# A gated graph network on one core: the order of the loads and of VectorE's work in the head, and fewer idle matmuls at the end

### What does this kernel compute?

```python
def gru(m, h):                      # w_ih, w_hh: 384 x 128
    i_r, i_z, i_n = split(m @ w_ih.T + b_ih)
    h_r, h_z, h_n = split(h @ w_hh.T + b_hh)
    r, z = sigmoid(i_r + h_r), sigmoid(i_z + h_z)
    n = tanh(i_n + r * h_n)
    return (1 - z) * n + z * h

A = (adj != 0)                      # adj: 32 x 256 x 256, x: 32 x 256 x 128
h = h0 = relu(layernorm(x))
for l in range(5):                  # weight: 5 x 128 x 128
    m = einsum('bnd,de->bne', h, weight[l])
    h = gru(einsum('bij,bid->bjd', A, m), h)
return x + h * mask
```

### What was edited?

The loads of w_ih and of the layers' weights are issued ahead of those of the second pair's features, and VectorE takes up w_ih and the layers before the second pair's statistics. VectorE instead of ScalarE copies the first layer's turned weight. The largest weight is found in two parts: w_ih and the layers first, w_hh later, with a matmul and a reduction of its own, and only the first layer's table is multiplied between the two. Pair 0's relu and halves are cut into three chunks and one. The table of layer 1 changes banks and is copied out by VectorE at the end of its head; its high half is made in step 3 and no longer in step 0, its low half later on GpSimd. VectorE makes the biases ahead of the second adjacency tile. Pair 3's relu comes in one piece before the gate of step 1. At the end of the kernel the runs of `keep_clock` go from 8 to 4 and from 2 to 1.

```diff
--- before.py
+++ after.py
@@ -27,7 +27,7 @@
 SHARED = 1
 LAST_SPLIT = STEPS - DIRECT - 1
 CONVERTED = 4 * GP + 1
-OUT_OF_BANK = (1, 4, 3)
+OUT_OF_BANK = (3, 4)
 HI_AT = (GP, 2 * GP + 1, 3 * GP + 1)
 LO_AT = (2 * GP - 1, 3 * GP - 1, 4 * GP - 1)
 SUM_AT = (19, 21, 23, 31)
@@ -121,9 +121,10 @@
         p_z2 = p_y
         p_n = [p_y, p_s]
 
-        p_v = [p_agg[1][:, 0:G3], p_z[:, 0:G3], p_y[:, 0:G3], p_s[:, 0:G3], p_in[:, 0:G3]]
+        p_v = [p_agg[1][:, 0:G3], p_s[:, 0:G3], p_y[:, 0:G3], p_z[:, 0:G3], p_in[:, 0:G3]]
         p_rows = p_y[:, G3:G3 + 70]
-        p_max = p_agg[0][:, 0:G3]
+        p_max = p_agg[0][:, 0:2 * D]
+        p_max_hh = p_r[:, 0:D]
 
 
         s_small_in = sem("small_in")
@@ -141,7 +142,11 @@
         s_pe_setup = sem("pe_setup")
         s_copied = sem("transposed_weights_copied")
         s_ih_copied = sem("transposed_w_ih_copied")
+        s_wl0_copied = sem("transposed_first_layer_copied")
+        s_x0_part = sem("h0_of_pair_0_three_chunks_ready")
+        s_h0hi_part = sem("h0_hi_of_pair_0_three_chunks_ready")
         s_v_copied = sem("v_out_of_bank")
+        s_v1_copied = sem("v1_out_of_bank")
         s_max = sem("weight_max_ready")
         s_whi = sem("weights_hi")
         s_weights = sem("weights_ready")
@@ -190,7 +195,11 @@
         block = ctx.enter_context(nc.Block())
 
 
-        IH, WL0, WL, HH, ROWS, MAX, V_0 = range(1, 8)
+        IH, WL0, WL, HH, ROWS, MAX, V_0, MAX_HH = range(1, 9)
+
+        def v_done(l):
+
+            return V_0 if l == 0 else MAX_HH + l
 
         def wait(eng, s, count):
 
@@ -329,9 +338,9 @@
                                  ).then_inc(s_out[w], 16)
 
             load_first_x(0)
-            load_first_x(1)
             sp.dma_start(ih_raw, w_ih.rearrange("(g f) e -> f g e", g=3)).then_inc(s_w_in[0], 16)
             sp.dma_start(w_raw, weight.rearrange("l d e -> d l e")).then_inc(s_w_in[2], 16)
+            load_first_x(1)
             sp.dma_start(hh_raw, w_hh.rearrange("(g f) e -> f g e", g=3)).then_inc(s_w_in[1], 16)
             load_first_x(2)
             sp.dma_start(adj_in[0][:, :, :], adj_v[0]).then_inc(s_adj_first, 16)
@@ -380,15 +389,20 @@
                 pe.wait_ge(s_small_in, 48)
                 nc.tensor.transpose(p_rows, rows[:, :], ident[0:70, 0:70]).then_inc(s_pe_setup, 1)
                 pe.wait_ge(s_max, 1)
-                for i in range(3):
+                for i in range(2):
                     t = nc.tensor.matmul(p_max[:, i * D:(i + 1) * D], w_max[:, i:i + 1].to_broadcast([128, 128]),
                                          ident_b[:, :], start=True, stop=True)
                 t.then_inc(s_pe_setup, 1)
                 pe.wait_ge(s_ih_copied, 1)
+                pe.wait_ge(s_wl0_copied, 1)
+                layer_weights(0)
+                pe.wait_ge(s_max, 2)
+                nc.tensor.matmul(p_max_hh, w_max[:, 2:3].to_broadcast([128, 128]), ident_b[:, :],
+                                 start=True, stop=True).then_inc(s_pe_setup, 1)
                 pe.wait_ge(s_copied, 1)
-                layer_weights(0)
+                layer_weights(1)
                 pe.wait_ge(s_copied, 2)
-                for l in range(1, L):
+                for l in range(2, L):
                     layer_weights(l)
                 aggregate(-1)
 
@@ -428,7 +442,7 @@
                     if o == k - 2 and i != SHARED:
                         last_state(i, o, c0, c1)
                         if i == SHARED + 1:
-                            keep_clock(2, p_in)
+                            keep_clock(1, p_in)
                 if real(k):
                     layer = k % GSTEPS // GP
                     pair = slot(k)
@@ -492,7 +506,7 @@
                         products(p_z2, 1, WT, (hi, lo), True, False, slice(N, COLS))
                         products(p_z2, 1, V, (ahi, alo), False, True, slice(N, COLS)).then_inc(s_pz, 1)
                         wait(pe, s_u, k + 2)
-                        keep_clock(8, p_in)
+                        keep_clock(4, p_in)
                         return
                     wait(pe, s_z, k)
                     products(p_z, 1, WT, (hi, lo), True, False)
@@ -509,15 +523,18 @@
             def layer_weights_hi(l):
 
                 if l in v_copy:
-                    act.wait_ge(s_v_copied, OUT_OF_BANK.index(l) + 1)
+                    if l == 1:
+                        act.wait_ge(s_v1_copied, 1)
+                    else:
+                        act.wait_ge(s_v_copied, OUT_OF_BANK.index(l) + 1)
                     nc.scalar.activation(VT[:, l, 0, :], v_copy[l][:, :], ACT.Copy).then_inc(s_whi, 1)
                     return
-                act.wait_ge(s_pe_setup, V_0 + l)
+                act.wait_ge(s_pe_setup, v_done(l))
                 nc.scalar.activation(VT[:, l, 0, :], p_v[l], ACT.Copy, scale=scales[:, 0:1]).then_inc(s_whi, 1)
 
             def out_of_bank(l):
 
-                act.wait_ge(s_pe_setup, V_0 + l)
+                act.wait_ge(s_pe_setup, v_done(l))
                 nc.scalar.activation(v_copy[l][:, :], p_v[l], ACT.Copy, scale=scales[:, 0:1]).then_inc(s_v_copied, 1)
 
             def relu(q, w, c):
@@ -555,12 +572,18 @@
                 act.dma_start(rows[0:64, :], mask_v).then_inc(s_small_in, 16)
                 act.dma_start(rows[64:67, :], b_ih.rearrange("(g f) -> g f", g=3)).then_inc(s_small_in, 16)
                 act.dma_start(rows[67:70, :], b_hh.rearrange("(g f) -> g f", g=3)).then_inc(s_small_in, 16)
-                first_state(0, 0, range(0, 4))
-                first_hi(0, 0)
-                act.wait_ge(s_pe_setup, WL0)
-                nc.scalar.activation(wlT[:, 0, :], p_in[:, 0:D], ACT.Copy).then_inc(s_copied, 1)
+                wait(act, s_shift, 1)
+                for c in range(3):
+                    t = relu(0, 0, c)
+                t.then_inc(s_x0_part, 1)
+                act.wait_ge(s_x0_part, 1)
+                nc.scalar.activation(hN[:, 0, 0, 0:3, :], h0[0][:, 0:3, :], ACT.Copy).then_inc(s_h0hi_part, 1)
+                first_state(0, 0, range(3, 4))
+                wait(act, s_x0, 1)
+                nc.scalar.activation(hN[:, 0, 0, 3:4, :], h0[0][:, 3:4, :], ACT.Copy).then_inc(s_h0hi, 1)
                 act.wait_ge(s_pe_setup, WL)
-                nc.scalar.activation(wlT[:, 1:L, :].rearrange("p l d -> p (l d)"), p_z[:, :], ACT.Copy
+                nc.scalar.activation(wlT[:, 1, :], p_z[:, 0:D], ACT.Copy).then_inc(s_copied, 1)
+                nc.scalar.activation(wlT[:, 2:L, :].rearrange("p l d -> p (l d)"), p_z[:, D:COLS], ACT.Copy
                                      ).then_inc(s_copied, 1)
                 first_state(1, 1, range(0, 4))
                 act.wait_ge(s_pe_setup, HH)
@@ -569,7 +592,7 @@
                 first_hi(1, 1)
                 act.wait_ge(s_scales, 2)
                 layer_weights_hi(0)
-                out_of_bank(1)
+                out_of_bank(3)
                 aggregated_hi(-1)
                 out_of_bank(4)
 
@@ -638,14 +661,11 @@
                 gate_r(0)
                 gate_z(0)
                 aggregated_hi(0)
-                out_of_bank(3)
-                layer_weights_hi(1)
-
-                act.wait_ge(s_v_copied, 3)
+
+                act.wait_ge(s_v1_copied, 1)
                 candidate(0, 0, slice(0, COLS))
-                first_state(3, 1, range(0, 2))
+                first_state(3, 1, range(0, 4))
                 gate_r(1)
-                first_state(3, 1, range(2, 4))
                 first_hi(3, 1)
                 gate_z(1)
                 aggregated_hi(1)
@@ -665,6 +685,8 @@
                         candidate(k - 1, i, cols)
                         if k == STEPS and i == 0:
                             last_gate(1)
+                if k == GP - 1:
+                    layer_weights_hi(1)
                 if p := prepared(k, 3):
                     first_hi(*p)
                 if real(k):
@@ -722,19 +744,20 @@
             def weight_scales():
 
                 dve.wait_ge(s_pe_setup, MAX)
-                chained(nc.vector.tensor_reduce(top[:, 0:3], p_max.rearrange("p (i c) -> p i c", i=3),
+                chained(nc.vector.tensor_reduce(top[:, 0:2], p_max.rearrange("p (i c) -> p i c", i=2),
                                                 AX.X, ALU.max))
                 mark(nc.vector.tensor_scalar(top[:, 0:1], top[:, 0:1], float(D), top[:, 1:2], ALU.mult, ALU.mult))
                 dve.wait_ge(s_x_in[2], 16)
                 chunk_statistics(2, 0, 0)
+                dve.wait_ge(s_pe_setup, MAX_HH)
+                mark(nc.vector.tensor_reduce(top[:, 2:3], p_max_hh, AX.X, ALU.max))
+                chunk_statistics(2, 0, 1)
                 settle()
                 mark(nc.vector.tensor_scalar(top[:, 3:4], top[:, 0:1], top[:, 2:3], 2.0 ** 100, ALU.max, ALU.min))
-                chunk_statistics(2, 0, 1)
-                settle()
-                mark(nc.vector.tensor_scalar(top[:, 3:4].bitcast(I32), top[:, 3:4].bitcast(I32), 0x7F800000,
```

(41 more changed lines are left out.)

### What does the profiler show before the change?

How to read it: one execution, slowest core, us unless ns; L and a number is a source line. 1 busy time by engine, 2 the same in 40 slices (tenths; PEclk the granted TensorE clock), 3 DMA queues, 4 the chain that set the end, 5 groups by cost and what they waited for, 6 DMA issues and landing times.

```text
span 401.4 us, 6763 instructions
## 1 busy us (share of the span) xinstructions
PE 395.7 (99%) x2175; PEld 216.2 (54%) x2175; DVE 343.3 (86%) x636; ACT 307.7 (77%) x498; POOL 272.8 (68%) x247
## 2 busy tenths in 40 slices
PE   7999999999999999999999999999999999999996
PEld 7555555555555555555555555555555555555555
DVE  6998988888998888988998889898899778786876
ACT  4997879797877787878777787979787766777765
POOL 3697667667678577678768768776867745445645
PEclk9999999999999999999999999999999999999999
DMA  8675573736343848455553638372643543442253
GB/s 241 155 146 133 67 173 56 158 55 157 65 68 80 169 89 164 88 123 112 123 81 79 166 61 166 82 158 52 158 74 59 88 89 52 88 54 55 52 80 105
DMA packets 125151, 42.35 MB, mean 106 GB/s; under 512 B 99062, under 2 KB 125116, under 8 KB 125116
## 3 DMA queue, kind: packets, MB, share of 16 engines
q1 hardware_dynamic: 124496, 41.63, 51.1%
q10 hardware_dynamic: 620, 0.30, 0.3%
HBM read 13.34 MB, written 4.19 MB: 44 GB/s over the span
## 4 chain that ended last, share of the span: by engine, by line
PE 95%; DVE 2%; ACT 1%; DMA 1%; issue 0%; POOL 0%; DVEq 0%
PE p_agg L422 17%; PE p_r L441 8%; PE p_z L443 8%; PE p_z L442 8%; PE p_r L443 8%; PE p_r L442 8%; PE p_z L441 8%; PE p_in L443 4%; PE p_in L442 4%; PE p_in L441 4%; PE p_hn L441 4%; PE p_hn L443 4%; PE p_hn L442 4%; DMA xs<-in_x 1%; PE p_in L360 1%; DVE stats L720 0%
## 5 line engine op out<-in xcount | busy, mean ns | idle before, releaser
L1028 POOL TENSOR_TENSOR hT<-h,hT 128x512 f16<-128x512 f32 x77 | 89.4, 1162 | 108.5 <-ACT hT L631 108.4
L1038 POOL TENSOR_TENSOR zh<-z,h 128x512 f32<-128x512 f32 (+1 forms) x81 | 112.0, 1383 | 3.4 <-ACT z L625 3.3
L422 PE MATMUL p_agg<-A,hN 128*128 128x256 f16 x640 | 82.9, 273 | 0.0
L549 ACT ACTIVATE agg<-p_agg 128x512 f16<-128x512 f32 x80 | 47.7, 597 | 38.0 <-PE p_agg L422 37.3
L422 PEld LDWEIGHTS p_agg<-A,hN 128*128 128x128 f16 x640 | 62.6, 98 | 24.4 <-issue 0.4
L897 DVE TENSOR_TENSOR ru<-ru,p_in 128x512 f32<-128x512 f32 (+1 forms) x81 | 55.2, 682 | 23.5 <-PE p_in L443 23.3
L625 ACT ACTIVATE z<-p_z,bias_rz,scales 128x512 f32<-128x512 f32 x79 | 61.3, 776 | 10.3 <-PE p_z L443 10.3
L618 ACT ACTIVATE ru<-p_r,bias_rz,scales 128x512 f32<-128x512 f32 x80 | 60.8, 760 | 1.8 <-PE p_r L443 1.8
L943 DVE SCALAR_TENSOR_TENSOR ru<-p_hn,bias_hn,ru 128x512 f32<-128x512 f32 x80 | 59.3, 742 | 0.7 <-ACT ru L618 0.5
L863 DVE TENSOR_TENSOR agg<-p_agg,agg 128x512 f16<-128x512 f32 x80 | 54.5, 681 | 0.9 <-ACT agg L549 0.9
L581 ACT ACTIVATE p_s<-ru,bias,scales 128x512 f32<-128x512 f32 (+1 forms) x49 | 37.9, 773 | 17.1 <-DVE ru L897 17.0
(11 more groups left out here) (142 smaller groups left out, 766.8 us busy)
## 6 DMA issues: line engine op xcount, KB each, us to landing
adj_in<-in_adj SPq DMA_DIRECT2D x16, 512.0 KB, 4.4
xs<-in_x SPq DMA_DIRECT2D x16, 256.0 KB, 4.4
out<-adj_in SPq DMA_DIRECT2D x14, 256.0 KB, 2.5
hN<-hT SPq DMA_TRANSPOSE x77, 3.1
h<-in_L_gnn_weight SPq DMA_DIRECT2D x1, 320.0 KB, 4.9
hT<-hN SPq DMA_TRANSPOSE x16, 3.0
out<-adj_in ACTq DMA_DIRECT2D x1, 256.0 KB, 2.4
out<-h SPq DMA_DIRECT2D x2, 128.0 KB, 2.3
```

The lines of the kernel that those rows point to most:

```text
L422: t = nc.tensor.matmul(p_agg[w][:, b * N:(b + 1) * N], hN[:, pair, part, 2 * b + hf, :], A[:, pair, 2 * b + hf, :], start=(m == 0), stop=( ...
L1028: nc.gpsimd.tensor_tensor(hT[:, pair, 1, :], h[:, pair, :], hT[:, pair, 0, :], ALU.subtract).then_inc(s_lo, 1)
L1038: nc.gpsimd.tensor_tensor(zh[k % 2][:, cols], z[k % 2][:, cols], h[:, slot(k), cols], ALU.mult).then_inc(s_zh, 1)
```

### How long did it take before?

| | |
|---|---|
| time, median of 3 runs (range) | 403.32 us (403.3 to 403.84) |
| profiled execution: its time, its span | 403.25 us, 401.4 us |
| TensorE matmul, busy | 395.7 us (99%) |
| VectorE, ScalarE, GpSimd, busy | 343.3, 307.7, 272.8 us |
| share of the chain that ended last: TensorE, VectorE, ScalarE, data transfers | 95%, 2%, 1%, 1% |
| TensorE busy in 0 to 13 us, 13 to 18, 18 to 23, 23 to 28, 28 to 33 | 10.86, 5.00, 4.91, 4.88, 5.00 us |
| TensorE busy from 63 to 390 us | 327.00 us |
| granted TensorE clock, from 0 to 390 us | 1.00 |

### What happened to the run time?

Change in run time: +0.43%.

The changed kernel takes 405.47 us (median of 7 runs, 404.26 to 405.63), the kernel before 403.3 us. The ratio over all these runs is 1.0043, with a 95% interval from 1.0033 to 1.0053: slower by 0.43%. The medians alone are 2.17 us apart, which is more, as the times fall into two groups: four of the seven runs took 405.47 to 405.63 us and three 404.26 to 404.95 us. The profiled execution took 405.47 us, its span is 403.7 us, so the span is 2.3 us longer (before 401.4 us). This execution belongs to the upper group.

A forecast was written before the change was run, and what follows sets the result against it. TensorE was taken to bound the kernel from its first step on. An unmoved step 0 and gains of 0.1 to 0.3 us in step 1 and 0.1 to 0.15 us at the end gave 403.05 us, range 402.4 to 404.0 us.

The forecast's parts named there:

- I put the scales about 0.9 us later.: Head: second pair's statistics and moments precede the last maximum, one reduction becomes two; common scale about 0.9 us later.
- Step 0 stays where it was, within 0.2 us.: First step: slack in front of the first aggregate's halves absorbs the later scales, so its start moves at most 0.2 us.
- The slack before step 0 and ScalarE's own take up most of the slide of the scales.: Head: the low half ended 0.5 us before TensorE used it; this and ScalarE's slack absorb most of about 0.9 us.
- A gain of 0.1 to 0.3 us in step 1: Step 1: TensorE waited 0.58 us for VectorE, which wins about 1 us and loses about 0.6; 0.1 to 0.3 us gained.
- A gain of 0.1 to 0.15 us at the end from fewer identity matmuls.: Kernel end: 8 passes instead of 16 let transposes start once the state is ready; 0.1 to 0.15 us gained.
- The other side, 403.9 us.: Later scales hold the first aggregate's halves, second adjacency tile holds second aggregation; 0.8 us together. Slower by over 0.2%: 0.15.
- The forecast sum, 0.2 to 0.4 us less: Whole kernel: step 0 unmoved, plus the gains in step 1 and at the end, together 0.2 to 0.4 us less.

### Why was the prediction wrong?

The forecast was 403.05 us, most likely no change beyond 0.2%; measured were 405.47 us, slower by 0.43% (0.33% to 0.53%).

The main cause is the pair of moves that puts the second pair's features behind the weights, in the loads and in VectorE's program. With these two moves undone together and the rest of the change in place the kernel takes 403.12 us, 2.35 us less; with only the move in VectorE's program undone it still takes 405.2 us. In the changed kernel VectorE finishes the maximum of w_ih at 5.56 us and then stands idle for 1.95 us, until TensorE has turned w_ih. TensorE turned it late because of its own queue: 24 passes of identity matmuls (the filler, there to keep it busy) occupy it from 1.59 to 7.08 us. With half of them left out w_ih was turned from 4.40 us on instead of 6.87, and the kernel took 404.02 us. In the kernel before VectorE made the second pair's statistics in that time; now they come later and push everything behind them.

- **"I put the scales about 0.9 us later."** This step failed. It counted only work of VectorE and put nothing for the wait in front of w_ih. The scales end 2.01 us later (12.95 against 10.94 us): 1.95 us of idle time, 0.41 us of added work, less 0.35 us because the first statistics start sooner. The 0.9 us also rested on a misreading: it had the second pair's statistics and moments move ahead of the last maximum, where they stood before the change too. In the kernel before, the filler already held the turn of w_ih until 6.25 us, later than the 5.56 us at which VectorE now wants it.
- **Step 0 stays where it was, within 0.2 us.** This failed too. Its first product starts 2.76 us later (16.53 against 13.77 us). GpSimd takes the second pair's scale and shift ahead of the first pair's low half, as before, but these now wait for VectorE's late statistics, so the first pair's transposing transfer starts at 13.10 us instead of 10.44. The forecast for step 0 followed VectorE, ScalarE and TensorE and left GpSimd's queue out. It is a second chain and not the main cause: with the low half put first, step 0 starts at 14.61 us, and the kernel still takes 404.7 us, because the first gate is at 19.28 us in place of 19.44.
- **The slack before step 0 and ScalarE's own take up most of the slide of the scales.** They do not. The slide goes through the third pair: late moments on VectorE, shift on GpSimd, a relu of 1.65 us and its high half on ScalarE, and behind them, in order, the first gate, at 19.44 us against 17.29. These 2.15 us are about what was lost before the tail: the first half of the last state is written 2.14 us later (398.27 against 396.13 us).
- **A gain of 0.1 to 0.3 us in step 1, as the bias sum no longer runs beside GpSimd.** The bias sum did get short: 0.16 us, before 1.14. In four kernels with the changed first steps the last state's write comes 378.50 to 378.52 us behind the first gate; in the kernel before it comes 378.84 us behind it. So the first steps gained about 0.3 us. Which of the edits in them gained it wasn't run, so that the bias sum did is not shown. The Trainium skill, page "GPSIMD Engine Reference", section "1. Specifications", says that GpSimd's interface to SBUF is shared with VectorE and contended by VectorE instructions with two SBUF inputs or in a two-port mode. The trace agrees for two inputs: the bias sum has two, and it took 1.14 us beside a GpSimd sum of 1.15 us. A VectorE instruction with one (128x4, to var_s) took 0.81 us while GpSimd made a low half beside it, and 0.17 us elsewhere; in which mode it ran no trace shows. Both ended just behind GpSimd's instruction, at 17.03 us against 17.01 in the kernel before and at 15.76 against 15.72 in the changed one, so what they paid was the rest of GpSimd's time.
- **A gain of 0.1 to 0.15 us at the end from fewer identity matmuls.** No run shows it. With only the identity matmuls at the end cut in the kernel before, VectorE's last product starts 0.24 us sooner behind the last state's write, as forecast, but the kernel takes 403.37 us against 403.3, and in its profile the end comes 0.12 us later behind that write. The runs' interval (0.1% either way) is too wide to exclude a gain of 0.1 us. The last 512 KB leave in one burst at up to 296 GB/s that starts with a part of GpSimd's, so the likely reason is that the burst, and not VectorE, sets the end.
- **The other side, 403.9 us.** It named the late scales and a late second aggregation, 0.8 us together. The late head alone, with its idle time, cost 2.35 us by the medians; the second aggregation held nothing, as TensorE has no gap between 18 and 23 us.

The forecast sum, 0.2 to 0.4 us less, is not refuted for the rest of the change: with the two moves undone the kernel takes 403.12 us, ratio 0.9991 (0.9982 to 1.0001). The step that sank the forecast is the one on the head.

### What carries over to other kernels?

Before a load is moved ahead, look at what its consumer is doing when the data comes: here w_ih was in place by 4.40 to 4.76 us in the runs with less filler, and in the changed kernel it was turned only at 6.87 us, behind filler in TensorE's queue, while the work that had been moved aside was what kept VectorE busy. Follow a late result through every in-order queue, the small helper's too: a scale and shift of 1.2 us of work, waiting for late statistics, held back the first product by about 2 us. When a block is removed and the time hardly moves, add up each chain to one common later event; the later sum names what binds next.

### What was not expected of the hardware?

The 24 identity passes at the start took 4.83 us in the kernel before, 5.49 us in the changed one, 5.49 us again where only the tail was cut, and 4.52 us with loads and statistics back, at a recorded granted clock of 1.00, the upper of its two levels, in all. In the kernel before the first four took 1.23 us, 0.31 us each, and eight later ones 1.06 us, 0.13 us each. The Trainium skill, page "TensorE: Matmul & The Clock Gate", section "Part 1: The HAM clock gate (the "warmup" mystery)", says that TensorE starts at its lower clock and that how many of the first matmuls run at it differs from run to run. The slow first passes would fit that, but the granted clock row does not show it, so their cause stays open. The kernel before nearly hid such a difference: with the 5.49 us filler and only its tail cut, the last state's write was at 396.31 us against 396.13. The changed kernel waits on the filler, so part of its spread (404.26 to 405.63 us in 7 runs) may come from it. But the kernel before spread nearly as far over its later runs (402.95 to 404.17 us in 41), and there is no profile of a run near 404.26 us, so that stays open too.
